# Gate weights in four gated loads, identities in four batches, looped warm-up matmuls, and an earlier drive piece on GpSimd

### What is the reference?

```python
def _rk4_step(q, p, drive, coupling, bias):
    dq1, dp1 = _derivative(q, p, drive, coupling, bias)
    dq2, dp2 = _derivative(q + 0.5 * DT * dq1, p + 0.5 * DT * dp1, drive, coupling, bias)
    dq3, dp3 = _derivative(q + 0.5 * DT * dq2, p + 0.5 * DT * dp2, drive, coupling, bias)
    dq4, dp4 = _derivative(q + DT * dq3, p + DT * dp3, drive, coupling, bias)
    ...
# _derivative: i_couple = tanh(q) @ coupling.T
#   dq = q - q ** 3 / 3.0 - p + drive + i_couple + bias; dp = EPSILON * (q + ALPHA - BETA * p)
def cell(h, x):
    gi = x @ W_ih + b_ih
    gh = h @ W_hh + b_hh
    ...
    n = jnp.tanh(i_n + r * h_n)
    h_new = (1.0 - z) * n + z * h
# x = x + rk4 scan(x); x = x + gru scan(x); x = x + interpolated samples(x); x = x + block attention, layernorm(x)
```

### What was edited?

The loads of the two gate weights are cut in halves by feature block; each half of `whh` is issued when a half of `wih` has landed, and what follows on that queue (bias selector, drive inputs) comes after. TensorE waits for each half where it is first read. The ten scaled identities come in four batches: number 0; 1 and 2; 3 to 5; and 6 to 9, which are made within step 0 after the second stage's q, together with the copies hT and hB. The 92 unrolled fillers and the 4 passes of a loop of two wide ones become 10 passes of that loop. GpSimd's drive piece stands before the z of stages three and four, no longer between zh and un.

```diff
--- before.py
+++ after.py
@@ -201,7 +201,8 @@
         ident = kon[:, K_ID:K_ID + P]
 
         ld_coup, ld_cond, ld_kon = sem("ld_coup"), sem("ld_cond"), sem("ld_kon")
-        ld_grid, ld_ih, ld_hh, ld_bias, ld_att, ld_kb = sem("ld_grid"), sem("ld_ih"), sem("ld_hh"), sem("ld_bias"), sem("ld_att"), sem("ld_kb")
+        ld_grid, ld_bias, ld_att, ld_kb = sem("ld_grid"), sem("ld_bias"), sem("ld_att"), sem("ld_kb")
+        ld_ih, ld_hh = [sem(f"ld_ih{r}") for r in range(R)], [sem(f"ld_hh{r}") for r in range(R)]
         ld_first, ld_lb, ld_x, ld_chunk, ld_rest = sem("ld_first"), sem("ld_lb"), sem("ld_x"), sem("ld_chunk"), sem("ld_rest")
         ld_ix = [sem(f"ld_ix{h}") for h in range(8)]
         zeroed, grid_step, grid_ready, grid_out = sem("zeroed"), sem("grid_step"), sem("grid_ready"), sem("grid_out")
@@ -259,8 +260,12 @@
             sp.dma_start(xT[:, 0:FIRST, :], x[:, 0:FIRST, :]).then_inc(ld_first, 16)
             sp.dma_start(coup[:, :, :], coup_t).then_inc(ld_coup, 16)
             sp.dma_start(bsrc[:, :], gate_b).then_inc(ld_bias, 16)
-            sp.dma_start(wih[:, :, :, :], w_ih).then_inc(ld_ih, 16)
-            sp.dma_start(whh[:, :, :, :], w_hh).then_inc(ld_hh, 16)
+            sp.dma_start(wih[:, 0, :, :], w_ih[:, 0, :, :]).then_inc(ld_ih[0], 16)
+            sp.dma_start(wih[:, 1, :, :], w_ih[:, 1, :, :]).then_inc(ld_ih[1], 16)
+            sp.wait_ge(ld_ih[0], 16)
+            sp.dma_start(whh[:, 0, :, :], w_hh[:, 0, :, :]).then_inc(ld_hh[0], 16)
+            sp.wait_ge(ld_ih[1], 16)
+            sp.dma_start(whh[:, 1, :, :], w_hh[:, 1, :, :]).then_inc(ld_hh[1], 16)
             sp.dma_start(bselw[:, :], kbsel).then_inc(ld_kb, 16)
             sp.dma_start(xT[:, FIRST:MIDDLE, :], x[:, FIRST:MIDDLE, :]).then_inc(ld_x, 16)
 
@@ -548,32 +553,40 @@
                 inject(2, 1, q1[:, :], False)
                 pe.wait_ge(x1_ready, t + 1)
                 if par:
-                    pe.wait_ge(ld_ih, 16)
+                    pe.wait_ge(ld_ih[0], 16)
                 gate_x(par, 0)
 
                 pe.wait_ge(t_ready, t * 4 + 2)
                 couple(2)
                 pe.wait_ge(z34_ready, t + 1)
                 pe.wait_ge(q_kept, t * 4 + 1)
+                if par:
+                    pe.wait_ge(onto_ready, 3)
                 inject(3, 0, z[:, 2, :], True)
                 inject(3, 1, q1[:, :], False)
                 inject(3, 2, q2[:, :], False)
+                if par:
+                    pe.wait_ge(ld_ih[1], 16)
                 gate_x(par, 1)
 
                 pe.wait_ge(t_ready, t * 4 + 3)
                 couple(3)
                 pe.wait_ge(q_kept, t * 4 + 2)
+                if par:
+                    pe.wait_ge(onto_ready, 4)
                 inject(4, 0, z[:, 3, :], True)
                 inject(4, 1, q1[:, :], False)
                 inject(4, 2, q2[:, :], False)
                 inject(4, 3, q3[:, :], False)
                 pe.wait_ge(hT_ready, t + 1)
                 if par:
-                    pe.wait_ge(ld_hh, 16)
+                    pe.wait_ge(ld_hh[0], 16)
                 gate_h(par, 0)
 
                 pe.wait_ge(t_ready, t * 4 + 4)
                 couple(4)
+                if par:
+                    pe.wait_ge(ld_hh[1], 16)
                 gate_h(par, 1)
                 if par:
                     pe.wait_ge(bias_act, 2)
@@ -590,9 +603,7 @@
                 gate_h(par, 1)
 
             pe.wait_ge(zeroed, 1)
-            for _ in range(92):
-                nc.tensor.matmul(p_gru[1][0:32, 0:32], bmov[:, 0:32], bmov[:, 0:32], start=True, stop=True, skip_group_check=True)
-            with pe.Fori(0, 4) as _:
+            with pe.Fori(0, 10) as _:
                 for _ in range(2):
                     nc.tensor.matmul(p_gru[1][:, 0:N], bmov[:, 0:P], bmov[:, :], start=True, stop=True, skip_group_check=True)
             nc.tensor.matmul(p_gru[1][:, 0:N], bmov[:, 0:P], bmov[:, :], start=True, stop=False, skip_group_check=True).then_inc(warmed, 1)
@@ -766,6 +777,8 @@
                     z2(t)
                     if inputs:
                         x_plus_q(t)
+                    if gates:
+                        late_drive(t)
                     pool.wait_ge(coupled, 4 * t)
                     z34(t)
                 if t == 0:
@@ -804,7 +817,6 @@
                 else:
                     pool.wait_ge(hB_last, 1)
                 nc.gpsimd.tensor_tensor(zh[:, :], zg[:, :], hB[:, :], ALU.mult).then_inc(zh_ready, 1)
-                late_drive(t)
                 if t < T:
                     pool.wait_ge(zc_ready, u + 1)
                     pool.wait_ge(n_ready, u + 1)
@@ -1004,6 +1016,12 @@
                 cubic(t, 2)
                 gather_p(t, 2)
                 next_q(t, 2)
+                if t == 0:
+                    for n in range(6, 10):
+                        ins = scaled_identity(n)
+                    ins.then_inc(onto_ready, 1)
+                    nc.vector.tensor_copy(hT[:, :], condT[:, :]).then_inc(hT_ready, 2)
+                    nc.vector.transpose(hB[:, :], condT[:, :]).then_inc(h0_ready, 1)
 
                 gather_p(t, 3)
                 cubic(t, 3)
@@ -1020,11 +1038,12 @@
             dve.wait_ge(ld_kon, 16)
             scaled_identity(0).then_inc(onto_ready, 1)
             cubic(0, 1)
-            for n in range(1, len(ONTO)):
+            for n in range(1, 3):
                 ins = scaled_identity(n)
             ins.then_inc(onto_ready, 1)
-            nc.vector.tensor_copy(hT[:, :], condT[:, :]).then_inc(hT_ready, 2)
-            nc.vector.transpose(hB[:, :], condT[:, :]).then_inc(h0_ready, 1)
+            for n in range(3, 6):
+                ins = scaled_identity(n)
+            ins.then_inc(onto_ready, 1)
             for t in range(T):
                 step(t, t >= 2)
             clip(T)
```

### What does the profiler show before the change?

The page is one execution under the profiler, slowest core; times in us unless marked ns, Lnnn a source line. Parts: engine busy times, 40 slices in busy tenths (PEclk is TensorE's granted clock), DMA queues, the critical chain, the costliest instruction groups (busy, mean ns, idle before and its releaser), DMA issues.

```text
span 189.4 us, 18751 instructions
## 1 busy us (share of the span) xinstructions
PE 171.3 (90%) x8065; PEld 119.8 (63%) x8065; DVE 146.7 (77%) x791; ACT 130.7 (69%) x581; POOL 130.2 (69%) x342
## 2 busy tenths in 40 slices
PE   7755999999999999999999999999999989998820
PEld 6434776676667776677667676766667756655610
DVE  2743888888888888888888888888888875227995
ACT  5442778887788887888888788877878889433310
POOL 3532567878888888888888788877767771625483
PEclk9999999999999999999999999999999999999985
DMA  5901304130002000200200020006400000000014
GB/s 145 362 12 61 116 0 147 64 111 0 0 3 111 0 0 19 95 0 2 82 30 0 2 112 0 0 3 206 126 2 0 0 2 5 2 3 0 0 55 166
DMA packets 5080, 9.69 MB, mean 51 GB/s; under 512 B 1080, under 2 KB 3136, under 8 KB 5056
## 3 DMA queue, kind: packets, MB, share of 16 engines
q1 hardware_dynamic: 4048, 8.76, 13.4%
q10 hardware_dynamic: 1008, 0.68, 1.2%
HBM read 8.36 MB, written 1.08 MB: 50 GB/s over the span
## 4 chain that ended last, share of the span: by engine, by line
PE 64%; DVE 19%; issue 6%; ACT 3%; POOL 3%; DMA 3%; SPq 1%; DVEq 0%; POOLq 0%
PE p_x L508 21%; PE p_x L500 18%; PE p_gru L526 9%; PE p_gru L520 8%; DVE p_x L928 5%; PE p_x L621 3%; DMA wih<-in_w_ih_dram 3%; DVE q L936 2%; ACT t_full L378 2%; DVE p_x L912 2%; DVE base L915 2%; PE p_x L535 2%; PE p_gru L515 2%; DVE p_x L930 1%; PE p_gru L650 1%
## 5 line engine op out<-in xcount | busy, mean ns | idle before, releaser
L508 PEld LDWEIGHTS p_x<-t_full,coup 128*32 128x32 f32 x4096 | 46.4, 111 | 29.4 <-ACT t_full L378 28.2
L508 PE MATMUL p_x<-t_full,coup 128*32 128x32 f32 x4096 | 59.8, 198 | 2.1 <-issue 1.1
L378 ACT ACTIVATE t_full<-p_x 128x64 f32<-128x64 f32 x127 | 28.5, 224 | 28.5 <-DVE p_x L928 23.7
L500 PE MATMUL p_x<-z,onto 128*32 128x64 f32 x1024 | 42.4, 229 | 2.3 <-issue 1.3
L500 PE MATMUL p_x<-q,onto 128*32 128x64 f32 x1536 | 42.2, 219 | 0.0
L520 PE MATMUL p_gru<-wih,x 128*32 128x192 f32 x528 | 36.0, 329 | 2.7 <-issue 1.5
L526 PE MATMUL p_gru<-whh,hT 128*32 128x192 f32 x528 | 35.9, 333 | 0.3 <-DVE hT L978 0.3
L333 ACT ACTIVATE dist<-ixb,kon 128x256 f32<-128x256 f32 x64 | 31.9, 501 | 0.1
L500 PEld LDWEIGHTS p_x<-q,onto 128*32 128x32 f32 x1536 | 31.7, 110 | 0.0
L928 DVE SCALAR_TENSOR_TENSOR p_x<-p_x,g 128x64 f32<-128x64 f32 x96 | 21.5, 224 | 9.5 <-PE p_x L508 5.1
L500 PEld LDWEIGHTS p_x<-z,onto 128*32 128x32 f32 x1024 | 23.9, 108 | 7.2 <-issue 2.8
(11 more groups left out here) (111 smaller groups left out, 298.3 us busy)
## 6 DMA issues: line engine op xcount, KB each, us to landing
ixb<-grid_scratch SPq DMA_DIRECT2D x8, 512.0 KB, 3.7
wih<-in_w_ih_dram SPq DMA_DIRECT2D x1, 768.0 KB, 5.5
whh<-in_w_hh_dram SPq DMA_DIRECT2D x1, 768.0 KB, 7.0
out_dram<-drv SPq DMA_DIRECT2D x4, 128.0 KB, 1.7
out_dram<-drv ACTq DMA_DIRECT2D x4, 128.0 KB, 1.7
xT<-in_x_dram SPq DMA_DIRECT2D x1, 448.0 KB, 4.1
coup<-in_coup_t_dram SPq DMA_DIRECT2D x1, 256.0 KB, 3.3
xT<-in_x_dram SPq DMA_DIRECT2D x1, 256.0 KB, 3.0
```

Of the source, the lines that this page charges most:

```text
L378: nc.scalar.activation(t_full[:, :], src, ACT.Tanh).then_inc(t_ready, 1)
L500: nc.tensor.matmul(bank[s][32 * j:32 * j + 32, :], onto[:, ONTO.index((s, k)), 32 * j:32 * j + 32], source, start=first, stop=False, skip_ ...
L508: ins = nc.tensor.matmul(bank[s][32 * j:32 * j + 32, 32 * rnn:32 * rnn + 32], coup[:, rm, P * rnn + 32 * j:P * rnn + 32 * j + 32], t_full[ ...
```

### How fast was the old version?

| what | value |
| --- | --- |
| median of 3 runs | 191.8 us |
| profiled execution: its own time | 191.21 us |
| profiled execution: span | 189.4 us |
| PE busy | 171.3 us (90%) |
| DVE busy | 146.7 us (77%) |
| ACT busy | 130.7 us (69%) |
| POOL busy | 130.2 us (69%) |
| granted TensorE clock, mean | 0.984 |
| chain that ended last, by engine | PE 64%; DVE 19%; issue 6%; ACT 3%; POOL 3%; DMA 3% |

### What happened to the run time?

The kernel now needs 1.1% more time.

The changed kernel takes 193.6 us, the median of 5 runs (193.46 to 194.65), against 191.8 us before. The ratio is 1.0109, 95% interval 1.008 to 1.0138, which is 2.1 us slower; the two medians alone differ by 1.8 us, since a ratio here isn't the quotient of two medians. Ratios are taken over the fast executions, those within 1.5% of the fastest of their kernel; only the run with the looped fillers alone has slower ones, two of 12.

A forecast was written before the change was run, and what follows sets the result against it. It took a loop of latencies through TensorE, VectorE and ScalarE to bound the steady steps, with VectorE's transpose of h waiting for GpSimd. 191.8 - 1.4 (steps) - 1.7 (start) = 188.7 us, range 187.2 to 190.6.

The forecast's parts named there:

- Put ahead of z34, the piece leaves the path of h: GpSimd's queue, steps 2 to 25: moving the drive piece up shortens each step by 0.06 us, 1.4 us in all.
- which I expect to fit into the time that TensorE waits for the second tanh: Steady steps: z of stages three and four comes a piece later, hidden in TensorE's wait, so at no cost.
- TensorE does wait for the later z: Rival, steady steps: 0.12 us of delay passed on, 24 steps lose 2.9 us, time near 193.5 us; slower 0.08.
- the forecast of 1.7 us less: Start of the kernel: fewer identities ahead, halved wih and fewer fillers make it 1.7 us shorter in all.
- so these stalls come later in the work, and I count the start as 1.7 us shorter: TensorE at the start: without the unrolled fillers' 184 instructions its stalls fall later in the work; start 1.7 us shorter.

### Why was the prediction wrong?

**The main cause of the measured outcome.** The drive piece on GpSimd was put ahead of the z of stages three and four, and the z is then late for TensorE. With this part alone the kernel took 192.97 us against 191.67, a ratio of 1.0082 (1.0059 to 1.0104) or 1.6 us; with everything but this part it took 1.0034 of before (1.0006 to 1.0062), against 1.0109 (1.008 to 1.0138) with it. The rest, about 0.8 us, is the bias selector's load, held behind two waits for weights: with its load moved ahead of them the ratio fell from 1.0109 to 1.0069, and with the piece also put back from 1.0034 to 0.9991. The intervals of each of these two pairs overlap slightly, so this size is rough, but both pairs say the same; the two parts add to a little more than the 2.1 us measured. How the late load costs it is open: in two executions whose clock stayed at 1.00 it cost 0.07 us by the third step. The mean granted clock is lower where the load is late (0.974 and 0.978, against 0.984 to 0.986), which points to the clock behind the gap that it leaves, but that isn't shown.

**The step that failed first: "Put ahead of z34, the piece leaves the path of h".** (z34 is the z of stages three and four.) On this the prediction's 24 x 0.06 = 1.4 us rest: steps with a piece would fall from 4.48 to 4.42 us. But the piece moved up within the same queue, and un and hB stand behind it in the new place as in the old. The runs show it. Counted from the first z of a step, un started at 2.45 us before and 2.44 after, and the transpose of h at 3.27 us in both; with the piece alone moved they stand at 2.44 and 3.27 too. In a step without a piece they start at 2.36 and 3.19 us. Only what the piece jumped over changed its time, and it got later: zh and the z of stages three and four came 0.70 us later. The old place had been nearly free, since GpSimd waits there 0.58 us for ScalarE in a step without a piece, and the piece filled that wait at a cost of 0.09 us to un. The new place has no wait to fill, so there it costs all of its 0.70.

**The second step that failed: the later z, "which I expect to fit into the time that TensorE waits for the second tanh".** The z had ended 0.21 us before the second stage's coupling began. Now it ended 0.48 after it, TensorE waited 0.19, and the third coupling came 1.22 us after the second instead of 1.08. The fourth then followed the third by 1.09 instead of 1.14, and the next step's z the fourth by 0.50 instead of 0.53: part of the delay ran into time in which the step had waited for the transpose of h anyway (the third stage's q came 0.63 us after its coupling began, and comes 0.52 after it now). A loss of 0.14 less 0.05 and 0.03 makes the 0.06 us by which this step grew, 4.54 against 4.48; every other step took 4.57. The delay was also larger than the piece's own length, 0.48 us, and that could have been read before: there the piece started 0.42 us after zh (62.13 to 62.55) and un 0.56 after the piece (62.55 to 63.11), together 0.98 us, where two neighbours of this kind start 0.28 apart without it.

**Its count was off too.** It took 24 steps at a gain of 0.06. In the kernel before, steps 18 to 20 already took 4.42 to 4.43 us, with pieces of 192 columns; only the 16 steps before them had 0.06 us to give, so 1 us at best and not 1.4.

**The rival was named, with a low chance, and its time fits by luck.** The prediction gave "TensorE does wait for the later z" as the strongest way to the other side and put slower at 8%. The mechanism was right. Its 193.5 us is close to the measured 193.6, but it comes from a net loss of 2.9 us in the steps and about 1.2 us won back at the start; the runs show 1.6 us lost by the piece and 0.8 more lost at the start.

**The start: the forecast of 1.7 us less.** The early part came as forecast: five identities instead of nine ahead of the first q brought it from 7.24 to 6.17 us, and half of wih let the first gate product begin at 6.91 instead of 8.15. (The five took 0.91 us, counted as 1.3, and the four moved ones 0.62, counted as 1.0.) Two things took it back. First, the waits also hold what stands behind them on the load queue. The prediction looked at wih and whh, and not at the 64 KB selector, whose cast stands ahead of a tanh in ScalarE's queue; ScalarE stood until 12.82 us, and TensorE 2.38. Second, and this holds with the selector repaired, TensorE's three stalls in its first two steps, for which nothing is waited for, set the end of the start. The prediction read them rightly as standing at fixed places of the instruction stream (taking out 92 fillers moved them by 91, 93 and 91 matmul rows) and then drew "so these stalls come later in the work, and I count the start as 1.7 us shorter". But the first stall then also ended later, at 11.8 to 12.2 us (three runs of the changed kernel with a part undone) against 11.14, and each next one ended 3.4 to 4.2 us after the one before. Their ends hardly followed the work ahead of them: with the selector late and TensorE held until 12.44 us the last two ended at 16.23 and 19.65 us, with it early at 16.17 and 19.59. With the selector early and the piece put back, a start that was 1.7 us ahead by the fourth tanh of step 1 was level at the first tanh of step 2 (20.62 against 20.59 us). Other single executions kept 0.3 to 1.1 us there, but no median shows a gain: with the selector early and the piece back the kernel takes 0.9991 of before (0.9967 to 1.0015), with both waits taken out and the piece back 1.0004 (0.9979 to 1.0029), and with the looped fillers alone 1.0008 (0.9981 to 1.0036). How much of the lead an average execution keeps is therefore open within some 0.3%. That fresh instructions are what TensorE waits for is argued from these places, not shown: the trace has no record of its fetches.

The Trainium skill, "Runtime: NRT & Kernel Launch", section "Instruction fetch mechanics", states that instructions are refilled in blocks of 256. This case agrees with that: between two stalls before lie some 250 rows of matmuls and weight loads. The page also says that the fetch is mostly hidden; here the stalls last 0.7 to 1.8 us each, and occur in the first pass of the loop alone.

### What carries over to other kernels?

Moving an instruction up within one queue doesn't take it out of the way of what stood behind it before: only what it jumps over changes its time, and that gets later. So look first whether the old place was a wait that the instruction filled for nothing, and whether the new one has a wait at all. Price the instruction by the distance between the starts of its neighbours, not by its length, and ask of each consumer how much slack it had. The same goes for a wait on a load queue: it gates all that follows, and a small late load can stop an engine through a cast ahead of its real work. A lead won in a start is worth only what is left of it behind the last stall that doesn't move with it.

### What did the runs show of the hardware?

A `tensor_scalar` of 128 x 256 on GpSimd with its bias read from a tile is 0.48 us long, and where GpSimd had no wait to fill it put off what followed by 0.70 us; `tensor_tensor` rows of 0.32 us start 0.28 us apart. Between zh and un, where GpSimd otherwise stood 0.58 us for ScalarE, the same piece put off un by 0.09 us.

Behind a gap of 2.2 to 2.4 us on TensorE the granted clock fell to 0.50 (the 1.2 GHz level) for some 4 us and more in one execution, and stayed at 1.00 (2.4 GHz) in another that had the same start; step 3 then began at 26.18 and 24.48 us. In the window 8 to 12 us, which holds the first part of the gap, TensorE was busy 1.96 us in the one and 1.75 us in the other. So single executions of such a start differ by more than the effects looked for, and the comparisons rest on several executions of each kernel.

TensorE's first pass through a loop of about 960 rows of matmuls and weight loads had three stalls of 0.7 to 1.8 us at fixed places of the stream, 1.50, 1.31 and 1.05 us in the kernel before. In the later passes none as long as 0.3 us showed that nothing was waited for.
